# Attention passes of a graph network: paired waits for sums, one wait for both additions of the preceding step, four sums ahead of the look-up, and VectorE's loop at a fixed place

## The diff under test

The sums of a step signal one semaphore for each pair of steps, and VectorE waits for the pair ahead of its even step. In the place of one wait for each head's addition there is one wait, for both additions of the preceding step, and none in step 0. `first`, the number of sums that TensorE makes ahead of the look-up, is 4 in both passes; it was 3 with two heads and 4 with one. VectorE's loop is placed at slot 0 of an instruction fetch block.

```diff
-def unrolled(eng, total, unroll, body, head, tail):
+def unrolled(eng, total, unroll, body, head, tail, loop=None):
...
-        with eng.Fori(head // unroll, head // unroll + turns) as it:
+        with (loop or eng.Fori)(head // unroll, head // unroll + turns) as it:
...
+def placed_loop(nc, engine):
+    def loop(start, end):
+        return nc.Fori(start, end, engines=[engine], head_slot={engine: 0})
+    return loop
...
+def snapped(eng, value):
+    return value if isinstance(value, int) else eng.snap(value)
...
-    first = 5 - heads
+    first = 4
...
-        sums_done = ring_sems(nc, st, f"{name}_sums_done", GS)
+        sums_done = ring_sems(nc, st, f"{name}_sums_done", HALF)
...
-                        ge(pool, sums_done[GS - 1], s - RING + 1)
+                        ge(pool, sums_done[HALF - 1], 2 * (s - RING + 1))
...
+                pair = snapped(dve, 2 * (go + 1)) if old else None
+                both = pair if heads == 2 else snapped(dve, heads * (go + 1)) if old else None
...
-                    dve.wait_ge(sums_done[j], go + 1)
+                    if j % 2 == 0:
+                        dve.wait_ge(sums_done[j // 2], pair)
                     if attend and j == 0:
                         dve.wait_ge(scale_set, s - 1)
+                    if j:
+                        dve.wait_ge(added[j - 1], both)
                     for h in range(heads):
-                        ge(dve, added[(j - 1) % GS], (go if j else go - 1) * heads + h + 1)
...
-            unrolled(dve, SLOTS, RING, slot, 4, 4)
+            unrolled(dve, SLOTS, RING, slot, 4, 4, placed_loop(nc, mybir.EngineType.DVE))
...
-                        .then_inc(sums_done[j], 1)
+                        .then_inc(sums_done[j // 2], 1)
...
-                    ge(act, sums_done[GS - 1], go - 1)
+                    ge(act, sums_done[HALF - 1], 2 * (go - 1))
```

## The program it belongs to

```python
def gat_layer(x, W, a_l, a_r, b, src, dst, num_nodes):
    heads, d = a_l.shape
    z = (x @ W).reshape(num_nodes, heads, d)
    e = jnp.einsum('nhd,hd->nh', z, a_l)[src] + jnp.einsum('nhd,hd->nh', z, a_r)[dst]
    e = jnp.where(e > 0, e, 0.2 * e)
    m = jax.ops.segment_max(e, dst, num_segments=num_nodes)
    ex = jnp.exp(e - m[dst])
    s = jax.ops.segment_sum(ex, dst, num_segments=num_nodes)
    out = jax.ops.segment_sum(z[src] * (ex / s[dst])[:, :, None], dst, num_segments=num_nodes)
    return out + b[None, :, :]

x = x + gnn_attention(layernorm(x))      # two gat_layers: edge_pass "e1" and "e2"
x = x + ffn_slice_attention(layernorm(x))
x = x + gin_layers(layernorm(x))         # two layers, "e3" and "e4"
x = x + layernorm(x) @ weight.T + bias
```

## The kernel as it stood

| what | value |
|---|---|
| median of 3 runs | 5582.48 us |
| profiled execution, its own time | 5584.73 us |
| its span | 5582.9 us |
| granted TensorE clock, mean | 0.856 |
| VectorE busy | 3839.9 us, 69% |
| TensorE busy | 3724.8 us, 67% |
| GpSimd busy | 3487.0 us, 62% |
| ScalarE busy | 2112.7 us, 38% |
| first attention pass | about 140 to 1400 us |
| second attention pass | about 1600 to 2600 us |

### One profiled run, no edit

The page is one execution under the profiler, slowest core; times in us unless marked ns, Lnnn a source line. Parts: engine busy times, 40 slices in busy tenths (PEclk is TensorE's granted clock), DMA queues, the critical chain, the costliest instruction groups (busy, mean ns, idle before and its releaser), DMA issues. The chain is left out here.

```text
span 5582.9 us, 86319 instructions
## 1 busy us (share of the span) xinstructions
PE 3724.8 (67%) x19039; PEld 2615.6 (47%) x19039; DVE 3839.9 (69%) x10975; ACT 2112.7 (38%) x6995; POOL 3487.0 (62%) x3697
## 2 busy tenths in 40 slices
PE   5566666666757777776498666666666666666657
PEld 3444444445434444444246444444455444444445
DVE  6698999998768888888786655555553555555556
ACT  0588888888356666665130000000003000000004
POOL 1466666666077777776330677777771777777762
PEclk7799999999889899999698787888877777788779
DMA  3344444444144444444304433333332333333332
GB/s 99 109 120 122 120 120 121 120 122 117 64 130 132 132 132 131 131 132 115 97 0 111 125 106 105 105 105 105 105 105 73 105 105 104 105 104 105 104 88 95
DMA packets 285941, 603.80 MB, mean 108 GB/s; under 512 B 70679, under 2 KB 143701, under 8 KB 285734
## 3 DMA queue, kind: packets, MB, share of 16 engines
q0 software_dynamic: 169600, 466.20, 30.6%
q1 hardware_dynamic: 94682, 115.82, 6.8%
q10 hardware_dynamic: 21452, 19.86, 1.1%
HBM read 555.40 MB, written 46.21 MB: 108 GB/s over the span
## 5 line engine op out<-in xcount | busy, mean ns | idle before, releaser
L972 POOL DMA_INDIRECT work<-rows_gat,idx_ring x1760 | 1666.6, 947 | 882.1 <-issue 516.5
L1855 POOL DMA_INDIRECT work<-rows_gin,gin_idx x1764 | 1671.7, 948 | 796.6 <-issue 673.2
L1973 PE MATMUL psum<-work,hot 128*128 128x257 f32 (+1 forms) x3528 | 1260.3, 520 | 800.3 <-DMA work<-rows_gin,gin_idx 394.3
L1914 DVE SCALAR_TENSOR_TENSOR arena<-arena,step_same,psum 128x257 f32 (+1 forms) x1764 | 849.1, 481 | 953.2 <-PE psum L1973 740.0
L1973 PEld LDWEIGHTS psum<-work,hot 128*128 128x128 f32 x3528 | 881.6, 265 | 1147.0 <-issue 569.3
L1166 PE MATMUL psum<-arena,hot 128*128 128x258 f32 (+1 forms) x3520 | 1058.6, 427 | 246.7 <-DVE arena L1031 187.9
L1031 DVE SCALAR_TENSOR_TENSOR arena<-arena,psum 128x129 f32 (+1 forms) x2640 | 951.6, 389 | 119.9 <-PE psum L1166 45.6
L1215 ACT ACTIVATE arena<-hot,arena 128x128 f32<-128x128 f32 x2640 | 793.9, 387 | 534.1 <-DVE arena L1001 494.8
L1238 ACT ACTIVATE arena<-work,arena 128x129 f32<-128x129 f32 (+1 forms) x2640 | 891.8, 425 | 11.1
L1166 PEld LDWEIGHTS psum<-arena,hot 128*128 128x128 f32 x3520 | 633.0, 203 | 538.3 <-DVE arena L1031 315.0
L1151 PE MATMUL psum<-ident,arena 128*128 128x128 f32 x2640 | 441.5, 315 | 472.9 <-DVE arena L1045 323.6
(11 more groups left out here) (303 smaller groups left out, 3599.9 us busy)
## 6 DMA issues: line engine op xcount, KB each, us to landing
arena<-dl_rows SPq DMA_DIRECT2D x220, 256.0 KB, 3.4
work<-rows_gin,gin_idx POOLq DMA_INDIRECT x1764, 2.8
work<-rows_gat,idx_ring POOLq DMA_INDIRECT x1760
rows_gat<-work SPq DMA_DIRECT2D x49, 130.0 KB, 1.8
rows_gat<-work SPq DMA_DIRECT2D x49, 129.0 KB, 2.2
rows_gin<-arena ACTq DMA_DIRECT2D x49, 128.5 KB, 3.8
x_rows<-arena ACTq DMA_DIRECT2D x49, 128.0 KB, 2.3
work<-x_rows SPq DMA_DIRECT2D x49, 128.0 KB, 3.9
```

The lines of the kernel that those rows point to most:

```text
L972: nc.gpsimd.indirect_dma_start(ring[:, c, j], None, table, bass.IndirectOffsetOnAxis(ap=idx_ring[:, c, j:j + 1], axis=0)).then_inc(rows_in ...
L1855: nc.gpsimd.indirect_dma_start(ring[:, c, j], None, table, bass.IndirectOffsetOnAxis(ap=idx_ring[:, c, j:j + 1], axis=0)).then_inc(rows_in ...
L1914: nc.vector.scalar_tensor_tensor(own, own, same[:, j:j + 1], sums(j), ALU.mult, ALU.add)\
L1973: nc.tensor.matmul(sums(j), pick[:, c % 2, j], ring[:, c, j], start=True, stop=True)\
```

## Expected

VectorE was taken to bound the first pass (busy 361 of 400 us), GpSimd's gathers the second. A 94 us gain less about 77 us cost gave 17 us off, so 5565 us; range 5515 to 5648 us.

## Timing with the edit

Change in run time: +2.6%.

The changed kernel takes 5726.89 us (median of four runs, 5719.53 to 5735.53) against 5581.8 us before: ratio 1.0264, 95% interval 1.0246 to 1.0282. It is 145 us slower, and outside the range that was given. Ratios and intervals leave out one run of the kernel before, beside the first four experiments, that took 6024.99 us at a granted clock of 0.583. A ratio can differ by up to 0.0008 from the quotient of the two medians beside it. The span of the profiled execution is 5727.5 us, and TensorE's mean granted clock 0.823 (before 0.856).

What follows compares the result with a forecast made beforehand.

Steps and rivals of the forecast that it cites:

- an end of repeated code fetches in VectorE's loop: First attention pass, VectorE's loop: if the refetch ends, 26 turns save 2.7 us each, 69 us.
- additions that wait longer for each other in the first pass: First pass: each addition waits for both of the step before, costing 0.5 to 0.8 us a slot, 55 to 88 us.
- The reading that the body was too long to be held: VectorE's loop in the first pass: its code exceeds what the engine holds, so it stalls 2.7 us once a turn.
- The size of the gain: First pass: stalls and late slots behind them go, 44.0 to 40.4 us a turn, up to 3.6 us each, 94 us.
- That nothing would change in the second pass: Second attention pass: GpSimd's eight gathers take about 10 us a slot and VectorE waits for rows, so no gain.
- That a step's additions would start about 0.2 us after the end of those before: VectorE's additions, first pass: dependent ones start about 0.2 us after the previous end; five or six of eight steps slip.
- the cost term: First pass: slipped addition steps less 0.22 us for PE's fourth sum, 0.5 to 0.8 us a slot, 55 to 88 us.
- The way that was named to a slower result: VectorE's loop: body still doesn't fit, stall stays, only the longer dependence counts, about 5645 us; chance one in four.

Runs made afterwards that it cites:

- the first four experiments: Changed kernel with waits by head, 5600.44 us; kernel before with placed loop, 5519.88; changed kernel with eight added transposes, 5610.16; changed kernel with sums one by one, 5665.33.

## Looking back

### Why the prediction was wrong

The prediction set a gain, an end of repeated code fetches in VectorE's loop, against a cost, additions that wait longer for each other in the first pass, and came to 5565 us. Measured were 5726.89 us.

The main cause of the 2.6% is the joint wait for both additions of the preceding step. Undone in the changed kernel, it gave back 2.2% (5600.44 us); added alone to a kernel with the placed loop, it took the ratio to the kernel before from 0.9904 to 1.0168 (5684.09 us). The steps of the change, added in turn, as ratios to the kernel before, with the length of the first pass (first to last one-hot operation) beside them:

| kernel | ratio | first pass, us |
|---|---|---|
| before | 1 | 1218.1 |
| and the loop placed | 0.9904 | 1159.5 |
| and four sums ahead | 0.9901 | 1167.3 |
| and sums in pairs | 1.0044 | 1236.1 |
| and the joint wait: the whole change | 1.0264 | 1352.2 |

The first pass's 134 us are then minus 59 for the placement, plus 8, 69 and 116 us. The lengths come from one profiled execution each, and the executions of one kernel differ by 10 us and more (5514.80 to 5526.07 us with the placed loop alone), so the 8 us are no more than that. The parts belong to this order: the pairs cost 1.4% before the joint wait and 1.0% after it.

Point by point:

- That code was fetched again at each turn of VectorE's loop, and that the change would end it, was right. Placing the loop alone ended it. The Trainium skill, "Runtime: NRT & Kernel Launch", section "Instruction fetch mechanics", says that a taken branch to code outside the blocks that an engine holds stalls it for a fetch; this trace agrees, with 2.7 us a turn and 90 fetch packets in 18 turns, and none once the loop is placed. The reading that the body was too long to be held did not hold: the body of the kernel with the loop placed alone lost no instruction, and was not fetched again.
- The size of the gain, put at up to 94 us, was too high. The placement alone gave 56 us (5576.24 to 5519.88). The forecast took the best slot of 10.09 us for every slot; with the stall gone the first pass took 1159.5 us over 109 slots, 10.6 us each, and VectorE waited 28.0 us in 800 for sums, where it had waited 19.3 us before.
- That nothing would change in the second pass was right: 1099.2 and 1100.5 us.
- That a step's additions would start about 0.2 us after the end of those before was right: the chain from step 1 to step 7 grew by 0.70 us in the median of the slots of 400 to 1200 us (4.61 to 5.31 us), where 0.5 to 0.8 us a slot was forecast. The forecast figure does not follow from its own terms, though: five or six steps of 0.2 us, less 0.22 us, are 0.78 to 0.98 us, over 110 slots 86 to 108 us. Against a gain of 94 us that leaves about nothing. That the written figure fits is luck to this extent.
- The step that failed is the cost term, "0.5 to 0.8 us a slot, over 110 slots 55 to 88 us". It counted VectorE's own delay, and what TensorE would do in answer it put at nothing: its sums were held to be there when step 0 (the first step of a slot) wants them. They were not: VectorE waited 1.39 us a slot for them (90.6 us in 65 slots). An undisturbed slot of 10.09 us, the 0.70 us and the 1.39 us make 12.2 us, and 65 slots in 800 us are 12.3 us each.
- Why they were late: TensorE's last sums of a slot hang on step 4's additions, its first transposes on the first maximum of the next slot, and the stretched additions lie between. Its idle time ahead of them grew from 2.3 to 2.5 us (in three slots of four) to 2.8 to 2.9 us, the granted clock fell from 0.96 to 0.83, and sixteen transposes took 3.27 us in the mean instead of 2.19 us. Part of the sums ran slowly as well, and step 0 now waited for two of them. With the sums waited for one by one again in the changed kernel, VectorE's wait was 46.0 us in 800 instead of 90.6 us, and the time 5665.33 us. With the joint wait alone and the placed loop, TensorE's gap was already 2.96 to 3.05 us and the clock 0.82. Eight idle transposes a slot, put into the gap of the changed kernel, brought the clock to 0.95, the wait to 0.37 us a slot, and the time from 5726.89 to 5610.16 us: so most of what was not forecast, 117 of 162 us, went through TensorE's clock. The Trainium skill, "TensorE: Matmul & The Clock Gate", section "HAM oscillation — how this bites in real kernels", tells of a kernel whose array falls back to half the clock at each turn of its loop, since TensorE waits there for a DMA. This trace agrees in part: the waits are on VectorE, and only a share of the work ran at the lower clock (0.83 in the mean).
- The way that was named to a slower result, a stall that stays, did not come about. The kernel got slower with the stall gone.

The trace of the kernel before gave a warning. After each stall of VectorE's loop TensorE had idled about 5 us and took about 3.4 us for its transposes, and step 0's additions waited, here 0.29 us:

```profile
1003.40 3.43 PE L1151 MATMUL psum<-ident,arena 128*128 128x128 f32 x16 [5.26 <-DVE arena L1045]
1007.52 0.61 DVE L1031 SCALAR_TENSOR_TENSOR arena<-arena,psum 128x129 f32 x2 [0.29 <-PE psum L1166]
```

The slack between transposes and step 0 was thus known to be used up at half the clock, and it was not asked whether a shorter gap could do the same.

What the pairs cost, 69 us in the first pass or 0.63 us a slot, can be followed in the traces of the two kernels that differ by them (placed loop, four sums ahead, waits by head). Over the slots of 400 to 1200 us the median chain from step 1 to step 7 is 4.30 us without pairs and 4.81 us with them, 0.51 us more. The wait at step 0 grew from 0.55 to 0.69 us a slot. Part of the longer chain stands ahead of the even steps: step 6 waits 0.16 us a slot for its pair, and in one slot step 4 starts 0.28 us behind the start of the operation before it, where it is 0.08 us without pairs. Which of the pair waits does it was not tried. Nor was the whole change without the placed loop run. Open also stays why the clock falls where it does (the first point of the last section).

### What to carry to other kernels

One wait in the place of two is not free where the second was hidden: waiting for the later of two producers put about 0.2 us a step into a chain that had no gap there. Where two engines hand work back and forth each slot, ask of every stretch of one what idle gap it opens in the other, and what that gap does to TensorE's clock. A loop with an idle time of fixed length once a turn that nothing releases is worth a placement by itself; here that one line, alone, is the faster kernel (ratio 0.9904).

### What the hardware showed beyond what was expected

- TensorE ran sixteen transposes in 2.19 us in some slots and in 2.9 to 3.4 us in others, with the same idle time ahead of them: with the placed loop and four sums ahead both stand behind a gap of 2.32 to 2.34 us. The length of that one gap doesn't settle the clock. In the kernel before there was a second gap of 0.8 us ahead of the look-up, and all 54 groups that could be read behind a gap of 2.3 to 2.5 us took 2.19 or 2.20 us.
- The same time can hide a gain and a loss. With the placed loop, a fourth sum ahead of the look-up shortened VectorE's chain of additions from 4.60 to 4.30 us a slot, and lengthened its wait at step 0 from 0.11 to 0.55 us, with the granted clock at 0.85 instead of 0.96. The two kernels cannot be told apart by their time (0.9901 and 0.9904).
- Added work can make a kernel faster: 560 more transposes in 800 us raised the granted clock from 0.83 to 0.95 and took 2.0% off.
- Where a loop's first instruction lies moved the time by 1.0% with the same instructions in the body.
